# Inverse roots of a windowed-attention block: logarithm and exponent on ScalarE with a Newton step on VectorE, the key mask read from PSUM, the late norms moved up

### What does this kernel compute?

```python
# x: (4, 128, 128, 48) float32; WIN 8, HEADS 3, HD 16, HID 192
h = layernorm(x, norm1_g, norm1_b)
hw = windows_of_8x8(h)                       # 1024 windows x 64 tokens x 48
q, k, v = split(hw @ qkv_w + qkv_b)          # 3 heads of 16
attn = softmax(einsum('bhnd,bhmd->bhnm', q * HD**-0.5, k) + bias)
out = einsum('bhnm,bhmd->bhnd', attn, v) @ proj_w + proj_b
x = x + windows_back(out)
h2 = layernorm(x, norm2_g, norm2_b)
return x + gelu(h2 @ fc1_w + fc1_b) @ fc2_w + fc2_b
```

### What was edited?

All inverse roots but the last become exp(-0.5 ln v) on ScalarE (`root_guess`) and one Newton step on VectorE (`newton_root`, three operations); the last norm keeps the power on GpSimd. One table that has both functions is loaded by hand, and Gelu's before the MLP. ScalarE copies the key mask once into spare columns of a scores bank in PSUM, and `mask_k` reads it there. The statistics of the last two norms are split by halves and placed right behind the projection of each half; one `normalise` comes before the token split it followed. The normalised tokens of the back norms get two buffers, so a half's scaling waits only for the transpose of two halves before the one it waited for.

```diff
-        normed2 = sb("normed2", [128, WIN, 2, PAD])
+        normed2 = sb("normed2", [128, 2, WIN, 2, PAD])
+        placed_mask = scores_ps[:, 0, 2 * HEADS * TOK:2 * HEADS * TOK + HEADS]
 GpSimd:
-            def root_half(half, step):
-                js = slice(HALF * half, HALF * half + HALF)
-                pool.tensor_tensor(windows(rstd[:, :])[:, :, js], windows(small[:, 7, :])[:, :, js],
-                                   windows(minus_half[:, :])[:, :, js], ALU.pow).then_inc(step, 2)
+            def job_scale(norm, half):
+                pool.wait_ge(small_step, NORM_STEPS * norm + 10)
+                if norm < LAST_NORM:
+                    pool.wait_ge(rstd_ok, norm + 2)
+                else:
+                    pool.wait_ge(power_ok, half + 1)
...
-                    wait(pool, turned2, 2 * n - 1 + half)
+                    wait(pool, turned2, 2 * n - 3 + half)
...
             for n in range(BATCHES):
                 lower(PAIRS * n)
+                job_scale(n, 0)
                 if n == 0:
-                    front_scale(1, 0)
-                    front_scale(1, 1)
-                else:
-                    job_root(n - 1, 1)
-                    job_scale(n - 1, 0)
+                    job_scale(n, 1)
                 lower(PAIRS * n + 1)
                 if n > 0:
-                    job_scale(n - 1, 1)
+                    job_scale(n, 1)
                 lower(PAIRS * n + 2)
-                job_sums(n)
-                job_centre(n, 0)
+                job_sums(n + 1)
+                job_centre(n + 1, 0)
                 lower(PAIRS * n + 3)
-                job_centre(n, 1)
-                job_root(n, 0)
+                job_centre(n + 1, 1)
 ScalarE:
+            def root_guess(norm):
...
+                act.activation(newton[:, 0, :], variance, ACT.Ln).then_inc(log_ok, 1)
+                act.wait_ge(log_ok, norm + 2)
+                act.activation(newton[:, 1, :], newton[:, 0, :], ACT.Exp, scale=-0.5).then_inc(guess_ok, 1)
+            act.preload_act_table_set("natural_log_exp_and_others")
...
+            act.activation(placed_mask, k_mask, ACT.Copy).then_inc(mask_placed, 1)
...
                 probs_t_out(p + 2, 1)
+                root_guess(n + 1)
...
-            act.activation(warm[:, :], first_small[:, 6, 0:1], ACT.Gelu, scale=0.0)
+            root_guess(back_norm(2))
+            act.preload_act_table_set("gelu_and_others")
 VectorE:
+            def newton_root(norm, root):
...
+                dve.wait_ge(guess_ok, norm + 2)
+                dve.tensor_tensor(square, guess, guess, ALU.mult).then_inc(newton_step, 1)
...
+                dve.scalar_tensor_tensor(correction, square, -0.5, variance, ALU.mult, ALU.mult
...
+                dve.scalar_tensor_tensor(root, correction, 1.5, guess, ALU.add, ALU.mult).then_inc(rstd_ok, 1)
...
-                                  broadcast(broadcast(k_mask, 1, 4), 3, TOK), ALU.mult).then_inc(k_ok, 1)
+                                  broadcast(broadcast(placed_mask, 1, 4), 3, TOK), ALU.mult).then_inc(k_ok, 1)
...
+            def late_stats(n, half):
+                groups = [WIN * a + HALF * half + j for a in range(2) for j in range(HALF)]
...
+                return take_stats(x2_batch(n).rearrange("p a j c -> p (a j) c"), groups)
...
                     tokens2_rest(0, 0)
+                newton_root(n + 1, rstd[:, :])
+
+            late_stats(BATCHES - 2, 0)
             normalise(pairs - 2)
             add_proj(BATCHES - 2, single_ps, 1)
-            dve.wait_ge(x2_ok, 2 * BATCHES - 2)
-            dve.wait_ge(small2_step, SMALL_STEPS + 3)
-            stats_back(2, 0)
-            stats_back(2, 1).then_inc(stats2_ok, 1)
+            late_stats(BATCHES - 2, 1).then_inc(stats_ok, 1)
+            normalise(pairs - 1)
             tokens2_rest(1, 1)
-            normalise(pairs - 1)
+            newton_root(back_norm(2), rstd[:, :])
             add_proj(BATCHES - 1, mixed_ps, 0)
+            late_stats(BATCHES - 1, 0)
             add_proj(BATCHES - 1, single_ps, 1)
+            late_stats(BATCHES - 1, 1).then_inc(stats_ok, 1)
             tokens2_rest(2, 0)
 ...
-                if r == 2:
-                    dve.wait_ge(x2_ok, 2 * BATCHES)
-                    dve.wait_ge(small2_step, SMALL_STEPS * 2 + 3)
-                    stats_back(3, 0)
-                    stats_back(3, 1).then_inc(stats2_ok, 1)
```

More of the change, by code:

```diff
@@ L89, in swin_block @@
         first_small = sb("first_small", [128, 7, GROUPS])
-        first_rstd = sb("first_rstd", [128, 2, GROUPS])
-        first_newton = sb("first_newton", [128, 2, 3, GROUPS])
-        warm = sb("warm", [128, 1])
+        first_rstd = sb("first_rstd", [128, GROUPS])
+        newton = sb("newton", [128, 4, GROUPS])
         warm_zeros = sb("warm_zeros", [128, 512])
@@ L174, in swin_block @@
         first_centred_ok = sem("first_centred_ok")
+        log_ok = sem("log_ok")
+        guess_ok = sem("guess_ok")
         newton_step = sem("newton_step")
-        first_root_ok = sem("first_root_ok")
+        rstd_ok = sem("rstd_ok")
+        power_ok = sem("power_ok")
         first_normed_ok = sem("first_normed_ok")
@@ L187, in swin_block @@
         qk_ok = sem("qk_ok")
+        mask_placed = sem("mask_placed")
         k_ok = sem("k_ok")
@@ L206, in swin_block @@
         x2_ok = sem("x2_ok")
-        stats2_ok = sem("stats2_ok")
         normed2_ok = sem("normed2_ok")
         biased2_ok = sem("biased2_ok")
-        small2_step = sem("small2_step")
         turned2 = sem("turned2")
@@ L219, in swin_block @@
         stored = sem("stored")
-        SMALL_STEPS = 14
-        FRONT_STEPS = 14
-        ROOT_STEPS = 4
+        NORM_STEPS = 10
+        LAST_NORM = 2 * BATCHES - 2
         FIRST_STEPS = 7
@@ L229, in swin_block, with back_norm @@
         pairs = PAIRS * BATCHES
-        def front_base(n):
-            return max(FRONT_STEPS * (n - 1) - ROOT_STEPS, 0)
+        def back_norm(n):
+            return BATCHES - 1 + n
         def x_groups(n):
@@ L348, in qk_of @@
             return bank[:, :, :].rearrange("p b (m ut) -> p b m ut", m=2)
-        early_variance = [first_small[:, FIRST_STEPS - 1, :], small[:, 7, :]]
         @block.gpsimd
@@ L361, in _ @@
             pool.memset(fourth[:, :], 0.25).then_inc(pool_consts, 1)
-            pool.memset(normed2[:, :, :, C:C + 1], 1.0)
-            pool.memset(normed2[:, :, :, C + 1:PAD], 0.0)
+            for buffer in range(2):
+                pool.memset(normed2[:, buffer, :, :, C:C + 1], 1.0)
+                pool.memset(normed2[:, buffer, :, :, C + 1:PAD], 0.0)
             pool.memset(wfc1_shared[:, :, :].bitcast(F32), 0.0)
@@ L413, in back_groups @@
                 return x2_batch(n).rearrange("p a j c -> p (a j) c")
[L415 to L422, removed]
-                wait(pool, turned2, 2 * n - 1 + half)
-                target = normed2[:, :, :, 0:C].rearrange("p j w c -> p w j c")
-                scale_half(pool, half, target).then_inc(normed2_ok, 1)
@@ L429, in job_sums @@
-            def job_sums(n):
-                if n < 2:
-                    front_sums(n + 2)
-                else:
[L433 to L438, removed]
-                else:
[L440 to L454, removed]
+            def norm_source(norm):
+                return x_groups(norm + 1) if norm < BATCHES - 1 else back_groups(norm - BATCHES + 1)
+            def job_sums(norm):
+                pool.wait_ge(stats_ok, norm + 1)
+                norm_sums(pool, NORM_STEPS * norm, small_step)
+            def job_centre(norm, w):
+                centre(pool, norm_source(norm), slice(WIN * w, WIN * w + WIN), small_step)
@@ new lines, in job_scale @@
+            def job_scale(norm, half):
+                pool.wait_ge(small_step, NORM_STEPS * norm + 10)
+                if norm < LAST_NORM:
+                    pool.wait_ge(rstd_ok, norm + 2)
+                else:
+                    pool.wait_ge(power_ok, half + 1)
+                if norm < BATCHES - 1:
+                    n = norm + 1
+                    wait(pool, turned, 2 * n - 1 + half)
+                    scale_half(pool, half, normed_windows).then_inc(normed_ok, 1)
+                else:
+                    n = norm - BATCHES + 1
+                    wait(pool, turned2, 2 * n - 3 + half)
+                    target = normed2[:, n % 2, :, :, 0:C].rearrange("p j w c -> p w j c")
+                    scale_half(pool, half, target).then_inc(normed2_ok, 1)
@@ L462, in lower @@
                                    broadcast(row_top[:, p % 2, :], 2, TOK), ALU.subtract).then_inc(lowered_ok, 1)
-            front_sums(1)
-            front_centre(1)
+            job_sums(0)
+            for w in range(2):
+                job_centre(0, w)
             for n in range(BATCHES):
                 lower(PAIRS * n)
+                job_scale(n, 0)
                 if n == 0:
-                    front_scale(1, 0)
-                    front_scale(1, 1)
-                else:
```

(109 more changed lines are left out.)

### Where does the old version spend its time?

How to read it: one execution, slowest core, us unless ns; L and a number is a source line. 1 busy time by engine, 2 the same in 40 slices (tenths; PEclk the granted TensorE clock), 3 DMA queues, 4 the chain that set the end, 5 groups by cost and what they waited for, 6 DMA issues and landing times.

```text
span 132.8 us, 4105 instructions; the slowest of 8 cores (130.7 to 132.8 us)
## 1 busy us (share of the span) xinstructions
PE 110.3 (83%) x1682; PEld 86.8 (65%) x1682; DVE 99.0 (75%) x269; ACT 80.9 (61%) x145; POOL 90.8 (68%) x128
## 2 busy tenths in 40 slices
PE   6595729985999899898998998985697999589990
PEld 2064518854589688686976877664476888568890
DVE  4894699699749999889999699995316896436711
ACT  3016725664287674787864879748945777567720
POOL 5065669186997699998789996899894239930000
PEclk9999995999689999999999999999869999999999
DMA  4999500000000000000000000000000102021013
GB/s 118 205 307 355 189 0 0 0 5 0 0 7 0 2 5 5 0 0 5 0 7 0 5 0 0 5 0 0 0 5 0 59 8 87 29 64 47 19 57 119
DMA packets 3345, 5.70 MB, mean 43 GB/s; under 512 B 256, under 2 KB 2688, under 8 KB 3200
## 3 DMA queue, kind: packets, MB, share of 16 engines
q1 hardware_dynamic: 3328, 5.45, 13.7%
HBM read 3.88 MB, written 1.57 MB: 41 GB/s over the span
## 4 chain that ended last, share of the span: by engine, by line
POOL 32%; PE 26%; DVE 14%; issue 13%; ACT 8%; DMA 4%; SPq 1%; POOLq 0%; DVEq 0%; ACTq 0%
POOL lowered L461 13%; POOL rstd L395 7%; PE probs_t_ps L616 5%; DMA first_weights<-first 4%; POOL centred L317 4%; DVE tokens_both L1068 3%; PE scores_ps L607 3%; DVE biased L1039 3%; DVE row_top L1044 3%; POOL normed L326 2%; PE pair_ps L591 2%; PE scores_ps L601 2%; PE probs_t_ps L553 2%; ACT tokens_both L825 2%; ACT tokens_high L821 2%
## 5 line engine op out<-in xcount | busy, mean ns | idle before, releaser
L461 POOL TENSOR_TENSOR lowered<-biased,row_top 128x768 f32<-128x768 f32 x16 | 31.7, 1983 | 10.4 <-DVE row_top L1044 10.4
L815 ACT ACTIVATE probs<-lowered 128x768 f32<-128x768 f32 x16 | 13.5, 844 | 18.3 <-POOL lowered L461 18.3
L395 POOL TENSOR_TENSOR rstd<-small,minus_half 128x8 f32<-128x8 f32 x12 | 19.7, 1650 | 0.0
L789 ACT ACTIVATE probs_t<-probs_t_ps 128x384 f32<-128x384 f32 x32 | 14.1, 489 | 6.9 <-PE probs_t_ps L553 6.7
L539 PE MATMUL scores_ps<-k_blocks,qk_t 64*64 64x192 f32 x256 | 14.4, 340 | 4.1 <-DVE k_blocks L1029 3.9
L553 PE MATMUL probs_t_ps<-first_weights,probs 128*128 128x128 f32 x96 | 14.6, 292 | 3.5 <-ACT probs L815 3.5
L1029 DVE TENSOR_TENSOR k_blocks<-qk_t,first_weights 128x768 f32<-128x768 f32 x16 | 16.0, 1002 | 1.9 <-ACT qk_t L863 1.9
L1039 DVE TENSOR_TENSOR biased<-scores_ps,other_weights 128x768 f32<-128x768 f32 x16 | 15.2, 952 | 2.7 <-PE scores_ps L539 2.6
L1068 DVE TENSOR_TENSOR tokens_both<-pair_ps,tokens_both 64x512 fp32r<-64x512 f32 x16 | 11.0, 688 | 8.2 <-ACT tokens_both L825 8.0
L553 PEld LDWEIGHTS probs_t_ps<-first_weights,probs 128*128 128x128 f32 x96 | 11.4, 149 | 7.2 <-ACT probs L815 7.2
L1044 DVE TENSOR_REDUCE row_top<-biased 128x12 f32<-128x768 f32 x16 | 15.2, 953 | 0.5
(11 more groups left out here) (101 smaller groups left out, 211.2 us busy)
## 6 DMA issues: line engine op xcount, KB each, us to landing
x<-x_back SPq DMA_DIRECT2D x1, 1536.0 KB, 12.6
out<-x SPq DMA_DIRECT2D x8, 192.0 KB, 2.0
x_in<-x_front SPq DMA_DIRECT2D x3, 384.0 KB, 8.4
other_weights<-other SPq DMA_DIRECT2D x1, 472.0 KB, 7.5
x_in<-x_front SPq DMA_DIRECT2D x2, 192.0 KB, 2.9
first_weights<-first SPq DMA_DIRECT2D x1, 241.5 KB, 5.0
```

The lines of the kernel that those rows point to most:

```text
L395: pool.tensor_tensor(windows(rstd[:, :])[:, :, js], windows(small[:, 7, :])[:, :, js], windows(minus_half[:, :])[:, :, js], ALU.pow).then_ ...
L461: pool.tensor_tensor(lowered[:, p % 2, :, :], biased[:, p % 2, :, :], broadcast(row_top[:, p % 2, :], 2, TOK), ALU.subtract).then_inc(lowe ...
L789: act.activation(turned_probs_out(e), turned_probs(e), ACT.Copy).then_inc(probs_t_ok, 1)
L815: act.activation(probs[:, p % 2, :, :, :, :].rearrange("p e h a t -> p a (e h) t"), lowered[:, p % 2, :, :].rearrange("p (a eh) t -> p a e ...
```

### How long did it take before?

| what | value |
|---|---|
| time, median of 3 runs | 135.62 us (135.11 to 135.72) |
| the profiled execution's own time | 134.78 us |
| its span on the slowest core (core 4) | 132.8 us |
| busy: PE / DVE / ACT / POOL | 110.3 / 99.0 / 80.9 / 90.8 us |
| chain that ended last, by engine | POOL 32%, PE 26%, DVE 14%, issue 13%, ACT 8%, DMA 4% |
| first subtraction of batches 1, 2, 3 starts in the chain | 41.97, 59.52, 77.14 us |
| VectorE idle in batch 0 (16 to 40 us), gaps of 0.2 us or more | 0.86, 0.20, 0.74, 1.68, 0.20 us |
| ScalarE table loads | 3, 1.28 us each |

### What was expected?

GpSimd was taken to bound the steady batches, then VectorE. Gains of 1.5 us (three steady batches), 1.5 us (first batch) and 5 us (tail), 8 of 135.6 us, less a little for collisions, gave 128.2 us, range 125.8 to 131.2 us.

### Did it help?

Slower: a run takes 0.76% more time than it did.

The kernel after takes 136.37 us (median of 20 runs, 135.63 to 137.52), the kernel before 135.48 us in the runs beside it (20 runs, 134.57 to 136.80). The ratio is 1.0076, with a 95% interval of 1.0050 to 1.0102: slower by about 1 us, where 128.2 us was forecast.

What follows compares the result with a forecast made beforehand.

Steps and rivals of the forecast that it cites:

- three small operations per norm: Added work on VectorE in return for the powers: three operations per norm, each 0.2 us or so.
- GpSimd bounded the batches: Steady batches, 17.6 us each: the chain of waits runs through GpSimd, busy 13.43 of 15 us.
- the subtraction's gain: GpSimd's sixteen subtractions: 1.98 to 1.47 us with the key mask in PSUM, some 0.5 us each, 8 us more off GpSimd.
- GpSimd at about 12 us per batch: Steady batches: GpSimd's work per batch once ten powers are off it and the subtractions are shorter.
- The ten powers: Ten of twelve power operations taken off GpSimd, 1.65 us each, 16.5 us in all.
- VectorE at 17.1 us per batch: Steady batches: VectorE takes over as the limit at about 17.1 us, so three batches give only 1.5 us.
- the first batch: First batch: two powers stand in the chain and VectorE idles about 3.7 us; some 1.5 us of gain.
- The tail: After the attention batches: last heads, clock, last norm and the norm before it, 5 us of gain in sum.
- The wait for the last heads: Tail: TensorE waits 2.52 us as VectorE splits tokens first; turning the order round gives about 1.7 us.
- The wait for the last norm: Tail: statistics ending near 102 us remove TensorE's 2.1 us wait, and 0.9 us at the norm before.
- The clock: Tail: the granted clock of 0.83 in the lull of TensorE's wait for the last heads may give 0.3 us.
- The named way to the other side: Six norms each pay two ScalarE table loads of 1.28 us, VectorE waiting: about 138 us; chance of slower 0.03.

### Why was the prediction wrong?

**The main cause.** The Newton steps landed on VectorE, which limits the batch once GpSimd is relieved, and they cost there three times what was counted. The forecast gave VectorE three small operations per norm of about 0.2 us each. All three read two tensors in SBUF, and in a steady batch the first two came while a GpSimd operation was in progress and stood still until it was over: 0.84 and 0.75 us, against 0.17 us for the third, which found GpSimd idle; 1.76 us per batch. With three operations at the same place that read one input each, they took 0.16 to 0.17 us each, the batch fell from 18.06 to 16.78 us and the kernel from 136.4 to 132.6 us. The Trainium skill, SBUF — State Buffer, in "SBUF: two separate sides", says that VectorE's operations with two SBUF inputs and GpSimd's operations that read SBUF share a pair of ports under an exclusive lock, and that the one that comes second fully blocks. The trace agrees: the two operations ended within 0.03 us of the end of a GpSimd operation that had started before them.

**GpSimd bounded the batches: right, and overcounted.** The change relieved GpSimd twice, by the key mask in PSUM and by taking ten powers off it. The mask was enough. With only the key mask moved to PSUM and every power kept on GpSimd, the batch went from 17.62 to 16.55 us, the attention stage (from the first to the last of the sixteen subtractions) from 67.1 to 63.4 us, and GpSimd's share of the chain of waits from 32% to 4%. The forecast had the subtraction's gain right (0.5 us each; 1983 to 1472 ns). It put GpSimd at about 12 us per batch; its own terms give some 10.6 us, and 10.73 us was measured, which changes nothing, as GpSimd no longer set the pace. The ten powers, 16.5 us of GpSimd, were then worth nothing: with the whole change but the powers kept there, attention took 63.4 us and GpSimd wasn't in the chain at all, while without the powers, and with the Newton operations cut to one input each, it took 63.8 us.

**VectorE at 17.1 us per batch: the step that failed.** VectorE was named as the next limit, rightly, but its batch was 18.06 us. The mis-sized term is the Newton work: 0.6 us forecast, 1.76 us measured; put into the forecast's 17.1 us it gives 18.3 us. How the 17.1 us was reached is not said in the forecast; VectorE's 16.2 us of work in a batch before, with 0.6 us more and 0.2 us less, is 16.6 us, and with Newton operations of 0.17 us the batch took 16.78 us. With the Newton work the attention stage lost all of the mask's 3.7 us and 0.3 us more, where 3 us of gain had been forecast (1.5 us of it in the first batch, which went only from 18.78 to 18.64 us).

**The tail, 5 us of gain forecast, 1.5 us of loss.** This is the larger part of the miss. Its terms:
- The wait for the last heads, which was to give 1.7 us, did fall by that (2.52 to 0.81 us). But it had run at the same time as Gelu's table load (92.58 to 93.86 us in the kernel before), and the next fc1 needs the first Gelu behind that load. With the inverse root of that norm taken off ScalarE TensorE still waited 0.81 and then 1.55 us, 2.4 in all: the term was worth nearly nothing.
- The forecast overlooked ScalarE's queue. The logarithm and exponent of a norm stand ahead of the Gelu table and wait 1.30 us for GpSimd's sums, so Gelu began at 96.6 us, and TensorE waited 3.31 us. With that one root by the power on GpSimd the kernel took 134.6 us, 1.8 less.
- The wait for the last norm (1.88 us in the trace, 2.1 in the forecast) did vanish. But the statistics ended at 105.3 us and not near 102, and they now stand in front of a token split, where TensorE's wait rose from 0.86 to 1.73 us instead of vanishing. Putting the split first changed nothing (136.4 us): VectorE owes the 1.9 us of statistics at either place.
- The clock was to give 0.3 us in the lull. It was lower instead: 0.66 to 0.83 between 90 and 100 us, where all cores had had 0.83. No run changed the clock alone, but among cores that ran the same kernel (after, with that one root by the power) those at 1.00 took 43.9 us for the tail and those at 0.66 to 0.71 45.9 to 46.1 us.

**The named way to the other side** (two table loads per norm) did not come: the profile after has no table load in the attention stage. The loss came another way.

With one input per Newton operation and that one root by the power the kernel took 130.1 us, and with all the powers left on GpSimd and no Newton step beyond the first two norms, 130.5 us, 3.6% under before. So the rest of the change was worth 5.2 us, where 7.4 us had been forecast in all, and the new root gave it back. What is still missing lies in the tail, which had fallen by 0.9 us (46.1 to 45.2) and not by 5; no run takes its terms apart further than above.

### What carries over to other kernels?

Before work moves from one engine to another, ask which engine limits once the first relief is in, and add up its floor with the new work on it: a relief beyond that floor is worth nothing, and the new work is paid in full. In these runs a small operation of VectorE with two inputs in SBUF cost what GpSimd's subtraction or centring in progress still had to run (0.84 and 0.75 us); with one input, or with one of two in PSUM, an operation cost only itself (0.17 us, and 0.94 us for the masking). A short operation ahead of a table load on ScalarE is as late as what it waits for, and everything behind it moves with it: a 1.30 us wait for GpSimd's sums and the two operations lengthened TensorE's wait for the first Gelu by 1.76 us (1.55 to 3.31).

### What did the runs show of the hardware?

- An operation of VectorE on 128x16 elements took 0.16 to 0.18 us, or up to 0.84 us with two SBUF inputs beside a GpSimd operation. The profile books the standstill as busy time of VectorE (587 and 655 ns on average against 175), so the engine looks loaded where it waits.
- It works both ways: in the kernel before, GpSimd's subtraction took 2.12 us where VectorE's key masking had just begun (0.95 us from 46.00 us, the subtraction from 46.16 us) and 1.47 us where none was under way. With the mask in PSUM all sixteen took 1.47 us, and the masking itself went from 1002 to 945 ns.
- The power on GpSimd takes 1.65 us for 128x8 elements, more than the subtraction of 128x768 (1.47 us), and did not lengthen the batch once it stood in idle time (16.55 us with the mask in PSUM and every power kept).
- TensorE's granted clock differed between cores with the same work. With the mask alone in PSUM, core 7 had it at half (0.5) in two slices of 3.3 us about 20 to 26 us and took 67.6 us for the attention stage, where six others took 63.4 us. The time is that of the slowest of eight cores, so a gain of 3.7 us in the median span of the profiled executions showed as 1.5 us in the time. Why a core is hit isn't settled by these runs.
- In the tail the same fc1 matmul took 0.47 us on a core at a granted clock of 1.00 and 0.77 us on one at half clock; the cores' tails were 43.9 us at 1.00 and 45.9 to 46.1 us at 0.66 to 0.71 over that stretch.
